# Both parts of y in one 512-column matmul for Q and K, and two shifts in the order of the work

## What was changed

Both parts of y lie side by side, so that the upper weights take them in one matmul of 512 columns; the lower weights take the high part alone and add to the columns of the low part. A bank then holds one block of Q or K: ScalarE moves the second half with the bias to SBUF, and VectorE adds the first half to it. That makes ten banks a quad in place of six, and VectorE's work is cut into smaller pieces between them. GpSimd adds the bias to x only after the softmax's shift of the quad's second pair. In the setup all mixing matrices are made before the fourth tile of weights, and the first y before the eighth and ninth.

```diff
+    y = sb("y", [P, 2, HC, 2, 2 * P], F32R)
-    y_hi = sb("y_hi", [P, 2, HC, 2 * P], F32R)
-    y_lo = sb("y_lo", [P, 2, HC, 2 * P], F32R)
...
-            def qk_part(q, i, slot):
...
-                for half in range(2):
-                    cols = slice((2 * i + half) * P, (2 * i + half + 1) * P)
-                    n = 0
-                    for h in range(HC):
-                        for w, y in ((wqk_hi, y_hi), (wqk_hi, y_lo), (wqk_lo, y_hi)):
-                            last = pe.matmul(qkv_ps[i % 2][:, half * 2 * P:(half + 1) * 2 * P], w[:, h, cols], y[:, slot, h, :],
-                                             start=(n == 0), stop=(n == 3 * HC - 1))
-                            n += 1
-                last.then_inc(qkv_acc, 1)
+            def qk_part(q, slot, *parts):
+                for i in parts:
+                    if i == 0:
+                        pe.wait_ge(y_low, 4 * (q + 1))
+                    bank_ready(q, i)
+                    both, small = qkv_ps[i % 2][:, :], qkv_ps[i % 2][:, 2 * P:4 * P]
+                    cols = slice(i * P, (i + 1) * P)
                     for h in range(HC):
+                        if h > 0:
+                            pe.matmul(small, wqk_lo[:, h - 1, cols], y[:, slot, h - 1, HIGH, :], start=False, stop=False,
+                                      skip_group_check=True)
+                        if h == HC - 1:
+                            pe.matmul(small, wqk_lo[:, h, cols], y[:, slot, h, HIGH, :], start=False, stop=False,
+                                      skip_group_check=True)
+                        last = pe.matmul(both, wqk_hi[:, h, cols], y[:, slot, h, :, :].rearrange("p a n -> p (a n)"),
+                                         start=(h == 0), stop=(h == HC - 1), skip_group_check=True)
+                    last.then_inc(qkv_acc, 1)
...
+            def small_sums(q, *parts):                                   # ScalarE
+                for i in parts:
+                    act.wait_ge(qkv_acc, QP * q + i + 1)
...
+                    nc.scalar.activation(qk_t[:, i, :], qkv_ps[i % 2][:, 2 * P:4 * P], ACT.Identity,
+                                         bias=qk_bias[:, i:i + 1]).then_inc(qk_low, 1)
...
-            def qk_part_out(q, i):
...
-                nc.vector.tensor_tensor(qk_t[:, 2 * i:2 * i + 2, :],
-                                        qkv_ps[i % 2][:, :].rearrange("p (a n) -> p a n", a=2),
-                                        qk_bias[:, 2 * i:2 * i + 2].unsqueeze(2).to_broadcast([P, 2, 2 * P]),
-                                        ALU.add).then_inc(qkv_out, 1)
+            def qk_part_out(q, *parts):                                  # VectorE
+                for i in parts:
...
+                    dve.wait_ge(qk_low, 2 * HP * q + i + 1)
+                    nc.vector.tensor_tensor(qk_t[:, i, :], qkv_ps[i % 2][:, 0:2 * P], qk_t[:, i, :],
+                                            ALU.add).then_inc(qkv_out, 1)
...
+                        if e == 0 and live(q - 1, QUADS):                # GpSimd, ahead of bias_x
+                            pool.wait_ge(shifted, 2 * q)
...
-EARLY = 9
+EARLY = 6
...
-                    for n in (mixes_at(k), mixes_at(k) + 1):             # TensorE, two at each of gates 5 to 8
+                    for n in range(MIXES):                               # all at gate 4
...
             def step(r, c, closing=False):                               # VectorE
-                    normalise(*pair(q - 1, 0))
-                    turn_probs(*pair(q - 1, 0))
-                    qk_part_out(q, 0)
-                    cut(*pair(q - 1, 1))
-                    shift(*pair(q - 1, 1))
-                    qk_part_out(q, 1)
-                    add_bias(*pair(q + 1, 0))
-                    normalise(*pair(q - 1, 1))
-                    turn_probs(*pair(q - 1, 1))
-                    qk_part_out(q, 2)
-                    qk_part_out(q, 3)
+                    normalise(*pair(q - 1, 0))
+                    turn_probs(*pair(q - 1, 0), 0)
+                    qk_part_out(q, 0)
+                    turn_probs(*pair(q - 1, 0), 1)
+                    qk_part_out(q, 1)
+                    cut(*pair(q - 1, 1))
+                    qk_part_out(q, 2)
+                    shift(*pair(q - 1, 1))
+                    qk_part_out(q, 3)
+                    add_bias(*pair(q + 1, 0))
+                    normalise(*pair(q - 1, 1))
+                    qk_part_out(q, 4)
+                    turn_probs(*pair(q - 1, 1), 0)
+                    qk_part_out(q, 5)
+                    turn_probs(*pair(q - 1, 1), 1)
+                    qk_part_out(q, 6)
+                    qk_part_out(q, 7)
```

More of the change, by code:

```diff
@@ L40 @@
 MIX_SLOTS = 4
-EARLY = 9
+EARLY = 6
 PARTS = 3
+QP = 2 * HP + 2
 KS = PARTS * PARTS * EXPERTS
@@ L59 @@
 X_AT = SUM_AT + 8 * KB
-WQK_AT = X_AT + 8 * KB + 32
-WO_AT = WQK_AT - 32 + KB // 2
+WQK_AT = X_AT + 8 * KB
+WO_AT = WQK_AT + KB // 2
 LOW_AT = WO_AT + 56 * KB
@@ L194, in build @@
     sb = Place(nc, Y_AT)
-    y_hi = sb("y_hi", [P, 2, HC, 2 * P], F32R)
-    y_lo = sb("y_lo", [P, 2, HC, 2 * P], F32R)
+    y = sb("y", [P, 2, HC, 2, 2 * P], F32R)
+    HIGH, LOW = 0, 1
     wv_hi = sb("wv_hi", [P, HC, PART], F32R)
@@ L208, in build @@
     x_sb = sb("x_sb", [P, 2, HID])
-    assert sb.next == WQK_AT - 32
+    assert sb.next == WQK_AT
     sb = Place(nc, WQK_AT)
@@ L241, in build @@
     bands_lo = sb("bands_lo", [P, 2, GROUPS, P], F32R)
+    vals_lo = sb("vals_lo", [P, 7, 2, P], F32R)
+    sb = Place(nc, Y_AT + 16 * KB)
     result = sb("result", [P, 2, HID])
-    vals_lo = sb("vals_lo", [P, 7, 2, P], F32R)
     sb = Place(nc, Y_AT + 24 * KB)
@@ L354, in half_of, with run_setup @@
         return slice(H4 * b, H4 * b + H4)
-    def run_setup(gate, tile, step):
+    def run_setup(gate, tile, mixed):
         gate(0)
@@ L360, in run_setup @@
             tile(f)
[L361 to L365, removed]
+            if f in (EARLY, EARLY + 1):
+                mixed(f - EARLY)
     def wt_out(part, n):
@@ L434, in load_vals @@
                 if ahead:
-                    sp.wait_ge(qkv_acc, 6 * QUADS)
+                    sp.wait_ge(qkv_acc, QP * QUADS)
                 elif live(r - 1):
@@ L530, in _ @@
                              exp_d.rearrange("h (k g) x -> (h k) (g x)", g=OG)).then_inc(parts_in, 16)
-            for f in range(3, 8):
+            for f in range(3, 7):
                 load_tile(f)
-            for n in range(0, MIXES, 2):
+            load_tile(7)
+            for n in range(MIXES):
                 store_mixed(n)
-                store_mixed(n + 1)
                 if n == 2:
@@ L539, in _ @@
                     sp.dma_start(convb_d.rearrange("t a (b o) -> (t a b) o", b=2), st.convb[:, :]).then_inc(biases_stored, 16)
+                if n == 1:
                     load_x(0, 0, 0)
+                if n == 3:
                     load_x(1, 0, 1)
-                if n < 4:
-                    load_tile(8 + n // 2)
+                if n == 5:
+                    load_tile(8)
             sp.wait_ge(biases_stored, 32)
@@ L548, in _ @@
             load_mix(1, 0, 1)
+            load_tile(9)
             load_tile(10)
@@ L561, in _ @@
                        (scale[:, :], ffn_scale.to_broadcast([P, 1]), convw_in))
-            sp.wait_ge(qkv_acc, 6 * (QUADS - 1))
+            sp.wait_ge(qkv_acc, QP * (QUADS - 1))
             sp.wait_ge(xb_stored, 16 * PAIRS)
@@ L567, in _ @@
             store_vals(*pair(LAST - 1, 0))
-            sp.wait_ge(qkv_acc, 6 * QUADS - 2)
+            sp.wait_ge(qkv_acc, QP * QUADS - 2)
             load_xb(*pair(0, 0))
@@ L632, in low_part @@
                     pool.wait_ge(y_high, 2 * t + b + 1)
-                    nc.gpsimd.tensor_tensor(y_lo[:, slot, :, cols], y_sum[:, :, rows_of(b)],
-                                            y_hi[:, slot, :, cols].bitcast(F32), ALU.subtract).then_inc(y_low, 1)
+                    nc.gpsimd.tensor_tensor(y[:, slot, :, LOW, cols], y_sum[:, :, rows_of(b)],
+                                            y[:, slot, :, HIGH, cols].bitcast(F32), ALU.subtract).then_inc(y_low, 1)
             def bias_x(t, r, c):
@@ L772, in gate @@
                                          accum_out=st.att_sum[:, 0:1]).then_inc(chain_act, 1)
[L773 to L778, removed]
+                if k == 4:
+                    for n in range(0, MIXES, 2):
+                        act.wait_ge(mix_acc, n + 1)
+                        if n >= MIX_SLOTS:
+                            act.wait_ge(mix_stored[n % MIX_SLOTS], 16 * (n // MIX_SLOTS))
+                        nc.scalar.activation(st.mix[:, n % MIX_SLOTS, :], mix_ps[0][:, :], ACT.Copy).then_inc(mix_out[0], 1)
             def tile_high(f):
@@ L797, in exponent @@
                 nc.scalar.activation(scores[:, :, :], scores[:, :, :], ACT.Exp).then_inc(exped, 1)
+            def small_sums(q, *parts):
+                for i in parts:
+                    if isinstance(q, int) and q == 0 and i == 0:
```

(124 more changed lines are left out.)

18 lines of the change are left out of this document (7 added, 11 removed).

## The computation

```python
def cond(x, ...):                      # per batch element b, x[b] is 64 x 1024
    att = softmax(mlp(cond_128))       # 8 experts
    agg_w = einsum('bk,koi->boi', att, weight); agg_b = att @ bias_k
    return einsum('boi,bih->boh', agg_w, x) + agg_b[:, :, None]
def attn(x, w_qkv, b_qkv, w_o, b_o):   # 64 rows, 8 heads of 64, causal
    q, k, v = split(x @ w_qkv.T + b_qkv)
    return softmax(masked(k q^T)) v @ w_o.T + b_o
x = x + attn(cond(x))                  # x: 128 x 64 x 1024, f32
x = x + scale * (conv9(x) + context) @ signs   # signs: 1024 x 1024 of +-1
```

## Baseline

| | |
|---|---|
| median of 3 runs | 2282.57 us (2282.14 to 2286.85) |
| profiled execution, its own time | 2283.64 us |
| its span | 2281.9 us |
| TensorE busy | 2233.3 us, 98% of the span |
| weight loads | 1997.5 us, 88% |
| VectorE | 1352.1 us, 59% |
| ScalarE | 403.3 us, 18% |
| GpSimd | 970.2 us, 43% |
| chain that ended last | TensorE 93%; the Q and K matmuls (L1338) 31% |

### One profiled run, no edit

How to read it: one execution, slowest core, us unless ns; L and a number is a source line. 1 busy time by engine, 2 the same in 40 slices (tenths; PEclk the granted TensorE clock), 3 DMA queues, 4 the chain that set the end, 5 groups by cost and what they waited for, 6 DMA issues and landing times.

```text
span 2281.9 us, 53562 instructions
## 1 busy us (share of the span) xinstructions
PE 2233.3 (98%) x20966; PEld 1997.5 (88%) x20966; DVE 1352.1 (59%) x2072; ACT 403.3 (18%) x699; POOL 970.2 (43%) x606
## 2 busy tenths in 40 slices
PE   6999999999999999999999989999999999999999
PEld 4999999898999899999999868888888888888887
DVE  4356566565656565656656675555655555655554
ACT  3111111111111111111111222222222222222221
POOL 1553434343434334343434464444444444444432
PEclk9999999999999999999999999999999999999999
DMA  6321212122222212121211367777777777777773
GB/s 205 129 91 53 95 56 86 67 80 72 72 81 71 82 61 91 55 91 58 86 66 72 94 174 203 195 199 207 203 192 201 193 194 197 199 194 194 198 198 124
DMA packets 183770, 295.37 MB, mean 129 GB/s; under 512 B 30692, under 2 KB 113636, under 8 KB 183524
## 3 DMA queue, kind: packets, MB, share of 16 engines
q1 hardware_dynamic: 183596, 292.62, 43.9%
HBM read 172.74 MB, written 119.80 MB: 128 GB/s over the span
## 4 chain that ended last, share of the span: by engine, by line
PE 93%; DMA 2%; POOL 1%; issue 1%; DVE 1%; SPq 1%; ACT 0%; DVEq 0%; ACTq 0%; POOLq 0%
PE qkv_ps L1338 31%; PE qkv_ps L1348 15%; PE qkv_ps L1518 10%; PE vo_ps L1518 10%; PE y_ps L1389 9%; PE score_ps L1500 7%; PE qkv_ps L1389 3%; PE y_ps L1317 3%; PE vo_ps L1380 2%; PE score_ps L1365 1%; DMA x<-xb_d 1%; POOL wo_lo L690 1%; DMA rows_z<-in_L_attn_w_qkv_dram 0%; POOL xb L642 0%; PE y_ps L1289 0%
## 5 line engine op out<-in xcount | busy, mean ns | idle before, releaser
L1338 PE MATMUL qkv_ps<-y_lo,wqk_hi 128*128 128x256 f32 x2048 | 575.5, 281 | 10.7 <-issue 10.7
L1338 PE MATMUL qkv_ps<-y_hi,wqk_hi 128*128 128x256 f32 x2048 | 579.0, 283 | 0.8 <-POOL y_lo L633 0.8
L1338 PE MATMUL qkv_ps<-y_hi,wqk_lo 128*128 128x256 f32 x2048 | 575.2, 281 | 0.0
L1338 PEld LDWEIGHTS qkv_ps<-y_hi,wqk_lo 128*128 128x128 f32 x2048 | 385.9, 188 | 11.9 <-issue 11.9
L1338 PEld LDWEIGHTS qkv_ps<-y_hi,wqk_hi 128*128 128x128 f32 x2048 | 385.8, 188 | 5.0 <-POOL y_lo L633 1.1
L1338 PEld LDWEIGHTS qkv_ps<-y_lo,wqk_hi 128*128 128x128 f32 x2048 | 385.8, 188 | 1.3
L720 POOL TENSOR_TENSOR conv_lo<-conv,conv_hi 128x512 fp32r<-128x512 f32 x128 | 176.1, 1396 | 384.2 <-ACT conv_hi L879 384.2
L633 POOL TENSOR_TENSOR y_lo<-y_sum,y_hi 128x512 fp32r<-128x512 f32 x128 | 175.8, 1395 | 285.9 <-ACT y_hi L805 285.9
L625 POOL TENSOR_TENSOR scores<-scores,masked 128x512 f32<-128x512 f32 x64 | 82.6, 1291 | 470.7 <-DVE scores L1024 470.7
L642 POOL TENSOR_TENSOR xb<-x_sb,bo_sb 128x1024 f32<-128x1024 f32 x64 | 252.7, 3948 | 6.9 <-DMA xb_d<-xb 6.9
L1060 DVE STREAM_TRANSPOSE probs_t<-scores 32x256 f32<-32x256 f32 x512 | 223.2, 436 | 9.5
(11 more groups left out here) (162 smaller groups left out, 4030.6 us busy)
## 6 DMA issues: line engine op xcount, KB each, us to landing
x_sb<-in_x_dram SPq DMA_DIRECT2D x64, 512.0 KB, 4.3
xb_d<-xb SPq DMA_DIRECT2D x64, 512.0 KB, 3.2
win<-x_d SPq DMA_DIRECT2D x512, 64.0 KB, 4.0
x_res<-x_d SPq DMA_DIRECT2D x64, 512.0 KB, 4.3
out_dram<-result SPq DMA_DIRECT2D x64, 512.0 KB, 3.0
x<-xb_d SPq DMA_DIRECT2D x62, 512.0 KB, 4.5
x_d<-x SPq DMA_DIRECT2D x62, 512.0 KB, 4.4
vals_d<-vals SPq DMA_DIRECT2D x64, 256.0 KB, 2.0
```

Of the source, the lines that this page charges most:

```text
L1338: last = pe.matmul(qkv_ps[i % 2][:, half * 2 * P:(half + 1) * 2 * P], w[:, h, cols], y[:, slot, h, :], start=(n == 0), stop=(n == 3 * HC - 1))
```

## On the chip

Faster: a run takes 1.0% less time than it did.

The changed kernel takes 2258.91 us (median of 4 runs, 2256.95 to 2260.82), the kernel before beside it 2282.73 us. The ratio is 0.9897 with a 95% interval of 0.9885 to 0.9909: 23.5 us less, 20.8 to 26.3 us. The profiled execution took 2256.95 us; its span is 2255.2 us.

The account below looks back on a forecast made before the run. The prediction took TensorE to bound the kernel where the change acts. Its terms summed as 2282.6 - 20 (merged matmuls) - 6 (setup) = 2256 us, with 2246 to 2267 us in 8 cases of 10.

Parts of the forecast that it names:

- TensorE bounds the attention stage: Attention stage: TensorE's instructions follow almost without a gap; other engines matter only if a PSUM bank comes free late.
- The term of the merged matmuls: Q and K, 2,048 row blocks: three 256-column matmuls become one of 512 and one of 256, about 20 us less.
- the row that the sum went by: Profile rows of 512-column matmuls: first and last lie 19 instructions apart, 4.32 us or 0.227 us each.
- The drains: Q and K banks, drained eight times a quad: first drain ends about 1 us before its bank is wanted, no wait counted.
- x's bias: Attention stage: the bias of x moves off VectorE's subtraction, which isn't on the path; no time was counted for it.
- the time could end on the other side: Drains late by 1 us at two banks of each quad: 64 us of waits against 26 gained, about 2320 us.
- The setup: Before the first product: mixing matrices made in one go ahead of the later tiles end it about 6 us earlier.

## Review

### Why the prediction was right, and which of its terms were not

The forecast was 2256 us (2246 to 2267); 2258.9 us was measured. The main cause of the gain is the merged matmul: with that matmul alone put back to two of 256 columns the kernel took 2286.0 us, a ratio of 1.0040 to the kernel before in place of 0.9897, so the merging is worth about 33 us (28 us by the stage of the quads in the traces, 1220.4 against 1192.2 us). The changed setup alone gave 5 us (2274.4 us, ratio 0.9978). The rest of the change (ten drains a quad, the layout, the new order) costs the difference, 1.0040 against 0.9978, about 14 us. That is a remainder and was not run by itself, so -33 - 5 + 14 gives the 24 us measured by construction; by the intervals the parts are known to 2 to 4 us.

- That TensorE bounds the attention stage held: 98% busy before and after, and no wait of TensorE for ScalarE's 118 us of new work shows.
- The term of the merged matmuls, 20 us, came from a slice of the hidden axis going from 0.356 to 0.346 us. Measured between before and after it went from 0.355 to 0.351 us, and an undisturbed quad from 38.52 to 38.23 us, 31 x 0.29 = 9 us: half. This was the mis-sized step. The durations were read where each kind follows itself; in the new order three narrow matmuls on the two halves of one bank take 0.360 us (measured with the wide one split) and the merged pair 0.351 us. The saving of a merged instruction itself, 9 ns, was nearly as forecast; what was missed is the 5 ns that the new arrangement adds to a slice. They don't come from other engines' work: with the wide matmul split, slices beside which VectorE, ScalarE and GpSimd were idle took the same 0.360 us. With the kinds in runs instead of in turn a slice took 0.349 us, so the order is a part of it. Another part is the row that the sum went by: 0.227 us is the pace of a long run of wide matmuls, and in the kernel before, too, the second to tenth of such a run lie 0.230 us apart. What makes these slower, and what the layout and the drains add, is open.
- A term was missing that made up for it: the gap after each jump back of TensorE's loop. By the list of waits it fell from 10.7 to 1.5 us; by the length of the quads at the loop's head against the others, which takes in the whole gap, from 13.1 to 4.7 us. That the jump causes it is shown: with four quads a turn instead of two, the kernel before had six gaps instead of 13 and took 4.8 us less. That the merging shrinks it is shown too: with the wide matmul split, and nothing else changed, 11.8 us in 13 gaps were back. So the shorter quads gave 9 and the gaps about 8 of the 17 us won in this stage.
- The drains: no wait of TensorE for a bank was foreseen, with about 1 us of slack at the first drain; none shows, and the slack there is 0.7 us. But the reason was incomplete. The prediction held that x's bias moves off VectorE's subtraction, "which isn't on the path". In the kernel before, it wasn't; with eight drains a quad it would be. The change lets GpSimd's bias wait for the subtraction; without that wait the kernel took 2272.0 us, 15 us more. In a quad of that run the subtraction takes 3.0 in place of 0.7 us, and the fifth block's drain ends 0.3 us after its bank is wanted; over the stage the weight loads wait 13.0 us for such drains. This is the way in which the prediction said the time could end on the other side, at a smaller size; that one wait in the change keeps it away.
- The setup, estimated at 6 us: the first product starts 7.5 us earlier in the traces, and the setup alone took 5.0 us off (3.0 to 7.3). Mechanism and size held: the product no longer waits for y but follows the last turned tile of weights, which the prediction had named as what is left to do.

So the sum came out by two errors that nearly cancel, 11 us too much for the matmuls and 8 us not seen in the loop. That they do is luck; that the merged matmul and the setup both shorten the path was foreseen.

### What to carry to other kernels

Merging two matmuls that share weights saves instructions, not columns; count the saving by instructions from rows where the kinds follow each other as they will, and look at what stands behind a loop's jump back, since there an instruction that works longer hides what the next one waits for. When a change makes other engines drain a bank twice as often, instructions that used to have slack get a deadline: look for the longest one between two drains, and for what slows it, before calling it off the path. When terms are measured apart, a forecast that hits can still be shown to have two wrong sizes.

### What the runs showed of the hardware

The jump back of TensorE's loop cost about 1 us (13.1 us in 13 jumps), 1.9 us after the quad's first product and behind 16 matmuls of 256 columns; in the changed kernel, where half of the first matmuls work twice as long, TensorE goes on for about 2.45 us and 14 matmuls first and then misses 0.1 to 0.5 us where a gap stands out. In both it is back at full pace some 2.6 to 3.0 us after the first product. That looks like a fetch of fixed length, partly hidden behind the instructions at hand; the length of the fetch itself was not measured apart. The Trainium skill ("Runtime: NRT & Kernel Launch", Instruction fetch mechanics) says that a taken branch to a target outside the pages held forces a fetch before execution can go on; the six gaps for six jumps agree, and the page gives no time for it.

A two-input instruction of VectorE beside a long one of GpSimd waited for that one's end: the subtraction took 3.01 us and ended 0.55 us after GpSimd's (0.54 to 0.56 in all 30 such quads), where it takes 0.69 us alone; transposes of four blocks beside the next such instruction of GpSimd took 1.76 and 1.80 us, as without it. The Trainium skill ("SBUF — State Buffer", SBUF: two separate sides) calls the pair of ports that both engines use an exclusive lock, held for the whole instruction, which a VectorE instruction with two SBUF inputs has to win; the trace agrees.

A matmul with its own weight load showed a fixed share beside its columns: 0.1187 us at 256 columns and 0.2274 us at 512 in the kernel before, so 2 x 0.1187 - 0.2274 = 10 ns, and 9 ns by splitting the wide matmul (0.360 against 0.351 us a slice). The Trainium skill ("TensorE: Matmul & The Clock Gate", Wait — 56ns, not 53.3ns?) states about 2.5 ns; over 2,048 merged matmuls that would be an estimated 5 us. Here the measured 9 ns decides.
